# A ones column in V for the softmax sums, other PSUM banks for P and C, and a new order of all engines, in an eight-core transformer kernel

## The chip, the cores and the metric

One Trainium2 chip; the program runs on 8 of its cores, each with one of the 8 sequences of the batch, with no traffic between cores. The time is the device time of the slowest core in microseconds; lower is better. TensorE is PE in the profile, VectorE DVE, ScalarE ACT, GpSimd POOL, and SyncE (SP) issues most of the DMAs.

## The reference

One full attention with a post layer norm, then a stack of 6 layers (windowed attention and a gated feed-forward part, both with residuals), then a last layer norm. All data is f32. Per core 256 tokens, 128 features, 16 heads of 64.

```
x = layernorm(x + attention(x))          # softmax over 256 keys, biases on q, k, v
for i in range(6):
    q, k, v = split(shift_tokens(x) @ Wqkv[i])
    q = rotary(l2norm(q) * q_scale[i]);  k = rotary(l2norm(k) * k_scale[i])
    sim = where(mask, -max, 8 * q @ k.T)         # windows of 32 queries, 64 keys
    x = softmax(sim) @ v @ Wo[i] + x             # = (exp(sim - m) @ v) / sum(exp(sim - m))
    h = (layernorm(shift_tokens(x)) * g + b) @ W1[i] + b1
    x = h[a] * gelu(h[gate]) @ W2[i] + b2 + x
x = layernorm(x0 + x)                            # x0: what went into the stack
```

## The kernel before

**Tiling.** Activations are kept transposed (features on partitions). The 256 tokens are two tiles of 128, t = 0 and 1. In a layer every tile goes through: four projections of 512 columns for Q and K (`project_qk`, L715) and two for V (`project_v`, L724); squares, rotary products and norms on ScalarE, VectorE and GpSimd (L947, L1174 to L1182, L561, L572); turns of q and k by matmuls with the identity (`turn`, L730) and copies out of PSUM by ScalarE (`store_qk`, L956 and L964); a mask matmul and 16 score matmuls for each half of the heads (`mask` L743, `score` L754); `maxima` (L1198), `shift` (L1204) and `exp` (L970); a turn of P (L730) and its copy (`store_turned`, L976); `weigh` (L773), 16 matmuls for a half; `norm_context` (L1222); a turn and copy of C, the context; `project_out` with WO (L790); `residual` (L1228); the layer norm, which is a centring matmul (`deviations`, L693), `square_dev` with a square, a logarithm and an exponential on ScalarE (L926 to L930), three small steps on VectorE (`dev_step`, L1131 to L1138), `normal` (L1145), a turn (`turn_xn`, L697) and `gain` (L1233, it makes xg); then `up` with W1 (L799), GELU, `hidden` (L1240) and `down` with W2 (L805). Tile 1 follows tile 0 by a part of a layer, so that one tile's softmax stands beside the other's layer norm.

**Sums of the softmax.** `sum_weights` adds the 64 exponentials of each head on VectorE, `recip_sums` takes the reciprocal, and `norm_context` multiplies what `weigh` left in PSUM by it. There are 4 halves in a layer (2 tiles, 2 halves), 24 in all:

```
nc.vector.tensor_reduce(sums[t][:, at], looks(P[t][...]), AX.X, ALU.add)           # L1210
nc.vector.reciprocal(rinv[t][:, at], sums[t][:, at])                               # L1215
nc.vector.tensor_tensor(heads(context[t][...]), heads(psAB[t][h][:, :]), rinv...)  # L1222
```

**PSUM.** Each tile has four banks of 512 f32 columns: psA and psB (projections, scores of half 0 and 1, then what `weigh` writes for the same half, then W1), psT (turns of q, k, C) and psC (V projections, turns of P, WO, centring, turned xn, W2).

**V.** `weigh` needs, for the queries of a window, two windows of V as 64 rows. So ScalarE copies the projected V to `V[t]` (`store_v`, L940), and SyncE's queue then lays overlapping blocks of 64 rows into `Vw[t]` by DMAs: 6 for tile 0 (`lay_out_v`, L517) and 10 for tile 1 (L517, L519 and `cross_v`, L506). `weigh` waits for all of its tile.

**First attention.** It goes through 8 pairs of heads: `project1` (L601) for q and k of a pair, `values1` (L612) for V of 8 heads, `score_pair1` (L622), `exp_head1` on ScalarE (L876), the context and the output product. The value bias is brought in as one row, spread over all partitions by a matmul with ones, `spread_vb` (L606), copied to SBUF by ScalarE (`store_vb`, L869) and added on VectorE (`store_v1`, L1046). `max_head1`, `recip1_head` and `scale_v1` are VectorE's part, `halve_consts` makes bf16 copies of the identity and the band, and GpSimd makes the six rotary tables (L557) after the last scaling of V.

**What sets the order.** Each engine runs in the order in which its code is written. In the layers that comes from tables of beats: for each operation, for the first, middle and last layers (`stage`), each tile and each half there is a number, and `over_beats` walks one count of time for all engines (8000 beats a layer, tile 1 set back by LAG), so a smaller number stands earlier. SyncE's queue is written by the same walk (LAY_OUT_V, CROSS_V, and LOAD_WQKV and LOAD_REST for the weights of later layers); the weights of layers 0 and 1 are loaded ahead of the walk, in the kernel's first lines (L475 to L503, `load_wqkv` L486). The order in the first attention is written out by hand.

## Time and profile before

| what | us |
|---|---|
| median of 2 runs (302.04 to 303.26) | 302.65 |
| the profiled execution's own time | 304.01 |
| its span (first to last instruction of the slowest core, core 2) | 302.2 |
| spans of the eight cores | 298.9, 299.7, 302.2, 302.0, 300.9, 297.7, 299.3, 297.5 |
| granted TensorE clock of them, mean | 0.997, 0.996, 0.985, 0.984, 0.984, 0.996, 0.996, 0.996 |
| busy: TensorE, VectorE, ScalarE, GpSimd | 274.5 (91%), 226.8 (75%), 215.0 (71%), 132.5 (44%) |

Busy time is summed over the whole span, in which the stages have different limits, so the windows by stage say more. The granted clock is a share of full speed; 1.00 is 2.4 GHz. "Idle before, releaser" says how long an engine stood before an instruction and what ended it. The page and the views are of core 2 where no other core is named.

### The profile page before, as it was taken

The page shows a single profiled execution, that of the slowest core. Times are in us where ns is not written, and L with a number is a line of the kernel's source. Part 1 is how long each engine was busy: PE and PEld are TensorE (multiplying, and loading weights), DVE is VectorE, ACT ScalarE, POOL GpSimd, SP SyncE. Part 2 cuts the span into 40 slices and gives each one's busy share as a digit, 9 for nine tenths or more (in the row PEclk, how much of TensorE's full clock was granted, in tenths as well). Part 3 has the DMA queues.
Part 4 walks back from the last instruction along what each step waited for, and adds up shares of the span by engine and source line. Part 5 has one row for each costly group of instructions (what it writes and reads, how often), then busy time and mean ns, then how long its engine had stood idle before and what let it go on. Part 6 is the DMA issues. An engine that isn't in the chain of part 4 may idle for free.

```text
span 302.2 us, 7484 instructions; the slowest of 8 cores (297.5 to 302.2 us)
## 1 busy us (share of the span) xinstructions
PE 274.5 (91%) x2778; PEld 193.8 (64%) x2796; DVE 226.8 (75%) x540; ACT 215.0 (71%) x527; POOL 132.5 (44%) x137
## 2 busy tenths in 40 slices
PE   8999999688799998999998999979999899988983
PEld 7655574377675577665687565867557775557872
DVE  3387548894559996699967789867899669997456
ACT  3589627986359985599866698766997569796453
POOL 9400185982016762067740278601677206782000
PEclk9999999999689999999999999999999999999998
DMA  7999300099000447602568006473042300285000
GB/s 148 306 314 280 120 2 0 20 195 234 8 3 0 105 125 160 186 2 72 149 155 223 3 6 151 142 177 126 0 123 73 81 2 0 62 218 113 2 0 17
DMA packets 17894, 31.00 MB, mean 103 GB/s; under 512 B 2881, under 2 KB 4673, under 8 KB 17858
## 3 DMA queue, kind: packets, MB, share of 16 engines
q1 hardware_dynamic: 17712, 30.48, 39.1%
q8 instruction: 22, 0.36, 0.6%
q14 instruction: 14, 0.11, 0.1%
q10 hardware_dynamic: 146, 0.04, 0.1%
HBM read 19.37 MB, written 0.13 MB: 65 GB/s over the span
## 4 chain that ended last, share of the span: by engine, by line
PE 63%; DVE 13%; ACT 9%; SPq 5%; issue 4%; DMA 3%; POOL 1%; DVEq 0%; ACTq 0%
PE psT L730 8%; PE psA L715 5%; PE psC L724 5%; PE psC L790 4%; PE psB L773 4%; PE psC L805 4%; SPq L517 3%; PE psB L715 3%; PE psA L799 3%; DMA Vw<-arena 3%; PE psC L730 3%; PE psA L754 3%; PE psC L632 3%; PE psB L799 3%; DVE arena L1174 2%
## 5 line engine op out<-in xcount | busy, mean ns | idle before, releaser
L561 POOL TENSOR_TENSOR arena<-arena 128x512 f32<-128x512 f32 x48 | 60.9, 1274 | 67.5 <-DVE arena L1176 67.5
L572 POOL TENSOR_TENSOR arena<-arena,rn 128x512 f32<-128x512 f32 x48 | 50.0, 1043 | 30.8 <-DVE rn L1193 29.8
L730 PE MATMUL psT<-ident,arena 128*128 128x128 f32 x288 | 43.1, 278 | 3.4 <-POOL arena L572 2.7
L730 PEld LDWEIGHTS psT<-ident,arena 128*128 128x128 f32 x288 | 33.3, 142 | 15.3 <-issue 9.1
L856 ACT ACT_TABLE_LOAD x25 | 32.1, 1283 | 3.0 <-DVE arena L1030 2.6
L964 ACT COPY kT<-psT 64x512 f32<-64x512 f32 x48 | 27.9, 580 | 4.8 <-PE psT L730 4.6
L1182 DVE TENSOR_REDUCE n<-arena 128x8 f32<-128x512 f32 x48 | 31.2, 676 | 0.0
L715 PE MATMUL psA<-wqkv,XS 128*128 128x512 f32 x48 | 25.5, 614 | 0.3 <-DVE XS L1154 0.3
L947 ACT ACTIVATE arena<-psA 128x512 f32<-128x512 f32 x24 | 14.4, 598 | 16.0 <-PE psA L715 14.9
L715 PE MATMUL psB<-wqkv,XS 128*128 128x512 f32 x48 | 25.2, 606 | 0.0
L790 PE MATMUL psC<-arena,rest 128*128 128x128 f32 x192 | 24.7, 280 | 0.2 <-ACT arena L976 0.2
L724 PE MATMUL psC<-wqkv,XS 128*128 128x512 f32 x48 | 24.7, 596 | 0.2
L790 PEld LDWEIGHTS psC<-arena,rest 128*128 128x128 f32 x192 | 23.1, 191 | 1.0 <-ACT arena L976 0.5
L970 ACT ACTIVATE arena<-arena 128x512 f32<-128x512 f32 x24 | 15.1, 628 | 11.7 <-DVE arena L1204 11.6
L1174 DVE TENSOR_TENSOR arena<-psA,tables 128x512 f32<-128x512 f32 x24 | 16.4, 683 | 6.5 <-ACT arena L947 6.5
L976 ACT COPY arena<-psT 128x512 f32<-128x512 f32 x24 | 14.1, 590 | 7.9 <-PE psT L730 7.8
L557 POOL TENSOR_TENSOR tables<-rotary,scales 128x512 f32<-128x512 f32 x6 | 7.4, 1278 | 25.7 <-DVE Vs L1064 25.7
L976 ACT COPY arena<-psC 128x512 f32<-128x512 f32 x24 | 13.9, 583 | 6.6 <-PE psC L730 6.5
L1210 DVE TENSOR_REDUCE sums<-arena 128x8 f32<-128x512 f32 x24 | 16.2, 680 | 2.4 <-ACT arena L970 2.2
L956 ACT COPY arena<-psT 128x512 f32<-128x512 f32 x24 | 13.9, 578 | 5.6 <-PE psT L730 5.6
L773 PE MATMUL psA<-Vw,arena 128*32 128x128 f32 x384 | 13.0, 275 | 4.7 <-DMA Vw<-arena 2.4
L1174 DVE TENSOR_TENSOR arena<-psB,tables 128x512 f32<-128x512 f32 x24 | 16.3, 680 | 0.3
(121 smaller groups left out, 595.3 us busy)
## 6 DMA issues: line engine op xcount, KB each, us to landing
wqkv<-wqkv_dram SPq DMA_DIRECT2D x36, 256.0 KB, 5.1
Vw<-arena SPq DMA_DIRECT2D x72, 128.0 KB, 2.4
rest<-rest_dram SPq DMA_DIRECT2D x12, 256.0 KB, 6.1
rest<-rest_dram SPq DMA_DIRECT2D x6, 341.0 KB, 7.9
Vw<-arena SPq DMA_DIRECT2D x24, 64.0 KB, 2.4
rest<-rest_dram SPq DMA_DIRECT2D x6, 192.0 KB, 5.0
scales<-scales_dram SPq DMA_DIRECT2D x1, 768.0 KB, 12.6
arena<-vw_dram SPq DMA_DIRECT2D x2, 256.0 KB, 7.0
```

The lines of the kernel that those rows point to most:

```text
L561: nc.gpsimd.tensor_tensor(qs[t][j], qs[t][j], qc[t][j % 2], ALU.add).then_inc(added[t], 1)
L572: nc.gpsimd.tensor_tensor(heads(qs[t][j]), heads(qs[t][j]), rn[t][:, HALF_HEADS * j:HALF_HEADS * j + HALF_HEADS].unsqueeze(2) .to_broadcas ...
L715: nc.tensor.matmul(psAB[t][j % 2][:, :], XS[:, l, tokens(t)], wqkv[:, l % 2, at:at + HALF], start=True, stop=True).then_inc(proj_done[t], 1)
L724: nc.tensor.matmul(psC[t][:, :], XS[:, l, tokens(t)], wqkv[:, l % 2, at:at + HALF], start=True, stop=True).then_inc(projv_done[t], 1)
L730: mm = nc.tensor.transpose(bank[:, 128 * c:128 * c + 128], source[:, 128 * c:128 * c + 128], ident[:, :])
L773: mm = nc.tensor.matmul(heads(psAB[t][h][WINDOW * i:WINDOW * i + WINDOW, 128 * c:128 * c + 128]), PT[t][:, HALF_PAIRS * h + c, WINDOW * i: ...
L790: mm = nc.tensor.matmul(psC[t][:, 0:128], rest[:, l % 2, WO + DIM * c:WO + DIM * c + DIM], cT[t][:, c, :], start=c == 0, stop=c == PAIRS - 1)
L856: nc.scalar.preload_act_table_set(name)
L964: last = nc.scalar.copy(kT[t][rows, chunks, a, front[t]:front[t] + PARTS], source[rows])
L976: nc.scalar.copy(dst, bank[:, :].rearrange("p (c t) -> p c t", t=PARTS)).then_inc(stored, 1)
L1174: nc.vector.tensor_tensor(heads(qc[t][j % 2]), heads(bank[:, :]), cos.unsqueeze(1).to_broadcast([PARTS, HALF_HEADS, HEAD]), ALU.mult).then ...
L1182: nc.vector.tensor_reduce(n2[t][:, HALF_HEADS * j:HALF_HEADS * j + HALF_HEADS], heads(squares[t][j % 2]), AX.X, ALU.add).then_inc(summed[t ...
```

## The change

**Ones column.** A head takes `VCOLS` = 65 columns in `V` and `Vw`: 64 values and a 1. GpSimd sets `V[t]` to ones once (`set_ones`), and `store_v` writes the 64 only. So each weighing matmul gives, for two heads, 130 columns, and every 65th is the sum of the weights. `sum_weights` is gone; `recip_sums` reads the column from PSUM, with `pv_done`. The columns of V in Wqkv are permuted on the host (`order`) so that `store_v` reads PSUM in the order in which it writes. The V copies are rows of 260 numbers (`VHALF`).

**Banks.** psA and psB of a tile are now one tensor `psAB[t]` of two banks, psT and psC are `psTC[t]`. Half 0 is weighed into both banks of psAB (260 columns each), and waits for both shifts, half 1 into both banks of psTC. P0 is turned in psT, P1 in psC, C0 and C1 in psA; WO goes to psB.

**Value bias.** `spread_vb`, `store_vb` and the row are gone; two DMAs from SyncE's queue with `partition_broadcast` fill `vb`.

**Start.** The initial loads have a new order, and the loads of layers 0 and 1 and the constants are mixed (the rotary table is the 24th, the second half of `vw` the 14th). GpSimd clears each buffer with its own semaphore and makes the tables without waiting for the end of the first attention. `lay_out_v` waits for `pv_done` of either tile. The written order of the first attention is new on all engines.

**Order in the layers.** Nearly every number in the beat tables is new; of them one stands here, the others read alike.

```diff
@@ tables
-TURNED_IN_C = ("P0", "P1")
-TURNED = ("q0", "k0", "q1", "k1", "C0", "C1"), ("q0", "k0", "q1", "k1", "C0", "C1")
+TURNED = "q0", "k0", "q1", "k1", "P0"
 CENTRE = (
-    (5160, 6840),
-    (7424, 6736),
-    (9240, 7368))
+    (14927, 14987),
+    (14589, 15139),
+    (16140, 14186))
@@
-            if name in TURNED_IN_C:
-                return psC[t], turned_c[t], turn_c_stored[t], len(TURNED_IN_C) * l + TURNED_IN_C.index(name)
-            return psT[t], turned[t], turn_stored[t], len(TURNED[t]) * l + TURNED[t].index(name)
+            if name == "P1":
+                return psC[t], turned_p[t], turn_p_stored[t], l
+            if name in ("C0", "C1"):
+                return psA[t], turned_c[t], turn_c_stored[t], 2 * l + int(name[1])
+            return psT[t], turned[t], turn_stored[t], len(TURNED) * l + TURNED.index(name)
@@ block.sync
+            def load_vb(h):
+                sp.dma_start(vb[:, HALF * h:HALF * h + HALF], d["vb"][HALF * h:HALF * h + HALF].partition_broadcast(PARTS)).then_inc(vb_in[h], 16)
@@
             load_qkw(0)
+            load_x()
             load_qkw(1)
             load_values(0)
             load_qkw(2)
+            load_const(0)
             load_qkw(3)
+            load_wqkv(0, 3)
+            load_vb(0)
...
+            load_wqkv(0, 0)
             load_values(1)
...
@@ def lay_out_v(l, t)
-                sp.wait_ge(cleared, 1)
-                if t == 0:
-                    need(sp, pv_done[0], 2 * l)
+                sp.wait_ge(values_cleared, t + 1)
+                need(sp, pv_done[t], 2 * l)
                 sp.wait_ge(v_stored[t], 2 * l + 2)
...
-                        sp.dma_start(Vw[t][at:at + LOOK, i - 1 + t, a], V[t][WINDOW * (i - 1):WINDOW * (i + 1), a]).then_inc(v_in[t], 16)
+                        sp.dma_start(Vw[t][at:at + LOOK, i - 1 + t, :, a], V[t][WINDOW * (i - 1):WINDOW * (i + 1), a].rearrange("p b c e -> p b (c e)")).then_inc(v_in[t], 16)
@@ block.gpsimd
-            pool.wait_ge(consts_in, 16 * 4)
-            pool.wait_ge(scales_in, 16)
-            pool.wait_ge(vs1, 2 * PAIRS)
+            clear_values(0)
+            set_ones(0)
...
+            make_tables(0)
...
@@ block.tensor
-            def spread_vb(h):
-                pe.wait_ge(vb_in, 16)
-                nc.tensor.matmul(psAB[1][h][:, :], warm[:, :], vb_row[:, HALF * h:HALF * h + HALF], start=True, stop=True).then_inc(vb_spread, 1)
@@ def weigh
                 pe.wait_ge(v_in[t], 16 * V_LOADS[t] * (l + 1))
+                if h == 0:
+                    pe.wait_ge(shifted[t], 2 * l + 2)
                 pe.wait_ge(stored, n + 1)
+                banks = (psAB, psTC)[h][t]
...
@@ def project_out
-                    mm = nc.tensor.matmul(psC[t][:, 0:128], rest[...], cT[t][:, c, :], start=c == 0, stop=c == PAIRS - 1)
+                    mm = nc.tensor.matmul(psB[t][:, 0:128], rest[...], cT[t][:, c, :], start=c == 0, stop=c == PAIRS - 1)
@@ block.scalar
-            def store_vb(h):
-                act.wait_ge(vb_spread, h + 1)
-                nc.scalar.copy(vb[:, HALF * h:HALF * h + HALF], psAB[1][h][:, :]).then_inc(vb_stored, 1)
...
-                nc.scalar.copy(V[t][:, :, HALF_PAIRS * h:HALF_PAIRS * h + HALF_PAIRS, :].rearrange("p a c e -> p c a e"), ...)
+                nc.scalar.copy(V[t][:, :, h, :, 0:HEAD], psC[t].rearrange("p (a c e) -> p a c e", a=2, e=HEAD)).then_inc(v_stored[t], 1)
@@ block.vector
-            def sum_weights(l, t, h):
-                at = slice(HALF_HEADS * h, HALF_HEADS * h + HALF_HEADS)
-                dve.wait_ge(exped[t], 2 * l + h + 1)
-                nc.vector.tensor_reduce(sums[t][:, at], looks(P[t][:, HALF * h:HALF * h + HALF]), AX.X, ALU.add).then_inc(sums_done[t], 1)
+            def weighed(t, h):
+                return (psAB, psTC)[h][t][:, :, 0:VHALF].rearrange("p g (k e) -> p g k e", e=VCOLS)
@@ def recip_sums
-                dve.wait_ge(sums_done[t], 2 * l + h + 1)
-                nc.vector.reciprocal(rinv[t][:, at], sums[t][:, at]).then_inc(recip_done[t], 1)
+                dve.wait_ge(pv_done[t], 2 * l + h + 1)
+                nc.vector.reciprocal(rinv[t][:, at].rearrange("p (g k) -> p g k", g=2).unsqueeze(3), weighed(t, h)[:, :, :, HEAD:HEAD + 1]).then_inc(recip_done[t], 1)
```

**Three places in the order.** The line numbers in the rows of after are those of the changed kernel.

TensorE at the start of the first attention, before (L601 projects q and k of a pair, L606 spreads the value bias, L612 projects V, L622 scores):

```order
L601 MATMUL psA<-arena 128x256 x2
L606 MATMUL psA<-arena,warm 128x512
L601 MATMUL psC<-arena 128x256 x2
L622 MATMUL psT<-arena 128x256 x4
L612 MATMUL psB<-arena 128x512
L601 MATMUL psA<-arena 128x256 x2
L606 MATMUL psB<-arena,warm 128x512
L612 MATMUL psB<-arena 128x512
```

The same place after (L658 projects, L667 is V, L675 scores):

```order
L658 MATMUL psAB<-arena 128x256 x2
L658 MATMUL psTC<-arena 128x256 x2
L667 MATMUL psAB<-arena 128x512
L658 MATMUL psAB<-arena 128x256 x2
L658 MATMUL psTC<-arena 128x256 x2
L675 MATMUL psTC<-arena 128x256 x4
L675 MATMUL psAB<-arena 128x256 x4
```

The spreading matmuls are gone, and four pairs are projected before the first scores, where two stood; two pairs are then scored in a row.

TensorE in a middle layer, where tile 0 comes out of its attention, before. In it, L790 is WO, L730 a turn (psT: keys of tile 1; psC: P), L693 centring, L743 and L754 mask and scores of half 1 of tile 1, L773 its weighing, L697 the turn of xn and L799 W1 of tile 0:

```order
L790 MATMUL psC<-arena,rest 128x128 x8
L730 MATMUL psT<-ident,arena 128x128 x4
L730 MATMUL psC<-ident,arena 128x128 x4
L693 MATMUL psC<-centre,XR 128x128
L743 MATMUL psB<-band_h,ident_h 128x512
L754 MATMUL psB<-kT,arena 32x128 x16
L773 MATMUL psA<-Vw,arena 32x128 x16
L697 MATMUL psC<-ident,xn 128x128
L799 MATMUL psA<-xg,rest 128x128 x2
```

The same place after: L847 is WO, L783 a turn, L708 centring, L797 and L807 mask and scores, L712 the turn of xn, L831 the weighing, L856 W1:

```order
L847 MATMUL psAB<-arena,rest 128x128 x4
L783 MATMUL psTC<-ident,arena 128x128 x4
L847 MATMUL psAB<-arena,rest 128x128 x4
L708 MATMUL psTC<-centre,XR 128x128
L797 MATMUL psAB<-band_h,ident_h 128x512
L807 MATMUL psAB<-kT,arena 32x128 x16
L783 MATMUL psTC<-ident,arena 128x128 x4
L712 MATMUL psTC<-ident,xn 128x128
L831 MATMUL psAB<-Vw,arena 32x130 x16
L856 MATMUL psAB<-xg,rest 128x128 x2
```

The two halves of WO (eight matmuls in a row before) now have a turn between them, the turn of keys ahead of the second scores stands before the second half of WO, and the centring stands right behind it. W1 keeps its place behind the first weighing.

VectorE at the same place, before. L1222 is the normalised context, L1198 and L1204 maxima and shift (psA: half 0 of tile 1, psB: half 1), L1228 the residual of tile 0, L1210 the sums of weights, L1131 to L1138 the deviation steps, L1145 `normal`, L1215 the reciprocal:

```order
L1222 TENSOR_TENSOR arena<-psB,rinv 128x512
L1198 TENSOR_REDUCE nm<-psA 128x8
L1204 TENSOR_TENSOR arena<-psA,nm 128x512
L1228 TENSOR_TENSOR XR<-psC,XS 64x128 x2
L1210 TENSOR_REDUCE sums<-arena 128x8
L1131 TENSOR_SCALAR spread<-var 128x1
L1135 TENSOR_SCALAR rdev<-rdev,spread 128x1
L1215 RECIPROCAL rinv<-sums 128x8
L1138 TENSOR_SCALAR rdev<-rdev 128x1
L1198 TENSOR_REDUCE nm<-psB 128x8
L1145 TENSOR_SCALAR xn<-psC,rdev 128x128
```

The same place after: L1279 the reciprocal, L1285 the context, L1291 the residual, L1264 and L1270 maxima and shift, L1137 to L1144 the deviation steps, L1151 `normal`:

```order
L1279 RECIPROCAL rinv<-psTC 128x8
L1285 TENSOR_TENSOR arena<-psTC,rinv 128x512
L1291 TENSOR_TENSOR XR<-psAB,XS 64x128 x2
L1264 TENSOR_REDUCE nm<-psAB 128x8
L1270 TENSOR_TENSOR arena<-psAB,nm 128x512
L1137 TENSOR_SCALAR spread<-var 128x1
L1141 TENSOR_SCALAR rdev<-rdev,spread 128x1
L1144 TENSOR_SCALAR rdev<-rdev 128x1
L1264 TENSOR_REDUCE nm<-psAB 128x8
L1151 TENSOR_SCALAR xn<-psTC,rdev 128x128
L1270 TENSOR_TENSOR arena<-psAB,nm 128x512
```

The residual of tile 0 moved ahead of the maxima and shift of tile 1's half 0, and the reduction L1210 is gone.

## Rows read from the trace of the kernel before

**Rows 1.** The page, its first line

```profile
span 302.2 us, 7484 instructions; the slowest of 8 cores (297.5 to 302.2 us)
```

**Rows 2.** Windows: us, each engine busy (x instructions), granted clock, DMA share, GB/s

```profile
5.00:39.50 34.50, 34.50 (x192) 20.63 (x191) 18.87 (x56) 24.85 (x90) 8.76 (x5) 1.00 0.80 241
...
44.20:84.20 40.00, 33.13 (x343) 23.24 (x347) 28.50 (x62) 27.58 (x61) 19.00 (x20) 0.92 0.39 87
...
124.27:164.36 40.09, 37.59 (x420) 26.62 (x423) 33.03 (x77) 30.76 (x71) 19.15 (x20) 1.00 0.47 121
...
244.70:302.20 57.50, 48.33 (x526) 36.06 (x529) 42.14 (x105) 37.20 (x89) 19.10 (x20) 0.98 0.23 54
```

**Rows 3.** Timeline, TensorE, middle layer: start, us, instruction, [idle before <- releaser]

```profile
154.64 2.05 PE L790 MATMUL psC<-arena,rest 128*128 128x128 f32 x16
...
157.40 0.47 PE L693 MATMUL psC<-centre,XR 128*128 128x128 f32 x2
158.48 1.08 PE L754 MATMUL psB<-kT,arena 128*32 128x128 f32 x32 [0.61 <-ACT kT L964]
159.91 1.08 PE L773 MATMUL psA<-Vw,arena 128*32 128x128 f32 x32 [0.34 <-ACT arena L976]
...
161.87 0.93 PE L799 MATMUL psA<-xg,rest 128*128 128x128 f32 x6 [0.59 <-DVE xg L1233]
...
164.36 1.00 PE L805 MATMUL psC<-hid,rest 128*128 128x128 f32 x6
```

**Rows 4.** Timeline, TensorE, layer 0, slowest core

```profile
44.22 1.10 PE L715 MATMUL psA<-wqkv,XS 128*128 128x512 f32 x2 [0.25 <-DVE XS L1154]
...
55.15 0.60 PE L730 MATMUL psT<-ident,arena 128*128 128x128 f32 x4 [2.45 <-POOL arena L572]
...
77.23 1.13 PE L773 MATMUL psA<-Vw,arena 128*32 128x128 f32 x32 [1.98 <-DMA Vw<-arena]
...
83.69 1.44 PE L805 MATMUL psC<-hid,rest 128*128 128x128 f32 x6
```

**Rows 5.** The same on a core that keeps its clock

```profile
44.03 1.10 PE L715 MATMUL psA<-wqkv,XS 128*128 128x512 f32 x2 [0.25 <-DVE XS L1154]
...
75.66 1.08 PE L773 MATMUL psA<-Vw,arena 128*32 128x128 f32 x32 [0.60 <-DMA Vw<-arena]
...
80.09 1.00 PE L805 MATMUL psC<-hid,rest 128*128 128x128 f32 x6
```

**Rows 6.** Windows, layer 0, slowest core

```profile
79.00:81.00 2.00, 1.74 (x8) 1.74 (x9) 1.40 (x3) 0.42 (x2) 0.00 (x0) 0.50 0.00 0
```

**Rows 7.** Timeline, SyncE's queue, layer 0

```profile
58.52 3.73 SPq L517 DMA_DIRECT2D Vw<-arena  x6
62.42 2.42 SPq L486 DMA_DIRECT2D wqkv<-wqkv_dram  x5
```

**Rows 8.** Groups by shape: busy us, mean ns of one, idle before

```profile
L1210 DVE TENSOR_REDUCE sums<-arena 128x8 f32<-128x512 f32 x24 | 16.2, 680 | 2.4 <-ACT arena L970 2.2
...
L606 PE MATMUL psA<-arena,warm 128*128 128x512 f32 x2 | 1.3, 720 | 0.0
```

**Rows 9.** Timeline, VectorE, middle layer

```profile
156.73 0.59 DVE L1228 TENSOR_TENSOR XR<-psC,XS 64x128 f32<-64x128 f32 x2 [1.48 <-PE psC L790]
...
160.81 0.68 DVE L1204 TENSOR_TENSOR arena<-psB,nm 128x512 f32<-128x512 f32 x1
```

**Rows 10.** Timeline, ScalarE, middle layer

```profile
158.36 0.28 ACT L926 ACTIVATE csq<-psC 128x128 f32<-128x128 f32 x1
```

**Rows 11.** DMA issues: KB each, us to landing

```profile
arena<-qkw_dram SPq DMA_DIRECT2D x1, 256.0 KB, 6.1
```

**Rows 12.** Timeline, ScalarE, first attention

```profile
9.90 0.48 ACT L876 ACTIVATE arena<-psT,nm 128x256 f32<-128x256 f32 x1 [2.06 <-DVE nm L1051]
...
35.27 0.49 ACT L876 ACTIVATE arena<-psB,nm 128x256 f32<-128x256 f32 x1
```

**Rows 13.** Timeline, TensorE, last stretch

```profile
288.06 0.46 PE L693 MATMUL psC<-centre,XR 128*128 128x128 f32 x2 [1.18 <-issue]
```

More of the change, by code:

```diff
@@ L920, in _ @@
             store_ctx1(7)
[L922 to L934 removed]
+            square_dev(0, 0)
+            square_dev(0, 1)
             def store_v(l, t, h):
@@ L1282, in last_beats @@
                 if s == LAST_SUM[t]:
[L1283 to L1286 removed]
+                    last_sum(t)
                 if s in LAST_DEV_STEPS[t]:
```

684 lines of the change are left out of this document (370 added, 314 removed), and 54 rows, old and new, of tables (ADD, NORM_STEPS, PROJECT_QK, ROTATE).

## The prediction

> **What bounds the kernel now.** I read the page's first line first: the slowest core's span is 302.2 us, the fastest one's 297.5 [rows 1]. All do the same work, so the slowest has a loss of its own. The windows by stage come next [rows 2]. In the first attention TensorE is busy for 34.50 of 34.50 us. Layer 0 takes 40.00 us with 33.13 busy and a mean clock of 0.92. A middle layer takes 40.09 us with 37.59 busy. The last stretch takes 57.50 us with 48.33 busy. VectorE is busy 33.03 us of a middle layer. So the middle layers are bound by TensorE, and only its 2.5 us of gaps per layer can be won or lost by order; work taken from VectorE pays only where VectorE is what a gap waits for.
>
> Where are these gaps? In the timeline of TensorE in a middle layer [rows 3] three stand together, where tile 0 is in its layer norm and tile 1 in its softmax: 0.61 us before the second scores of tile 1 (wait for its turned keys), 0.34 before its first weighing (wait for turned P), 0.59 before W1 of tile 0 (wait for xg). In layer 0 the slowest core waits 1.98 us for the V copies before tile 1's first weighing [rows 4], a good core 0.60 us [rows 5]. After it the granted clock of the slowest core falls from full speed (2.4 GHz) to half (1.2 GHz): 0.50 in the window from 79 to 81 us [rows 6]; the good core stays at full speed. The V copies of tile 0 were followed on SyncE's queue by five weight loads of 256 KB before those of tile 1 [rows 7].
>
> All sums are made against the profiled execution, 304.01 us with a span of 302.2. The two unprofiled runs have a median of 302.65, so I take the difference off that.
>
> **The change part by part.**
>
> Sums by a column of ones. 24 VectorE reductions of 680 ns go, 16.2 us in all or 2.7 per layer [rows 8]; the reciprocals stay but now wait for the weighing and read PSUM. None of the three big gaps above waits for a reduction of the sums, so the removal alone is worth nothing on the path. The wait costs a little: after weighing half 0 of tile 0, a reciprocal (some 0.2), a normalising product (0.69) and the turn of C0 must follow, and only one turn (0.5) lies beside them. I get 0.15 us per layer. Reading 8 values from PSUM at a stride is not in the trace; bound: 0 to 0.15 us more each, and 0.05 taken. The 130 columns instead of 128 in 64 matmuls per layer lie between nothing and 2/128 of their 4.0 us, 0.06; I take 0. The V copies carry 130 KB in twice as many runs. Their issues stay at some 0.6 us (3.73 for six), since weight loads of 128 rows are issued in 0.48 (2.42 for five) [rows 7]; I take no change, at most 1 us later, and tile 1's copies have about 4 us of slack in a middle layer.
>
> Middle layers, new order: the term that decides. I walked one layer of the new order by hand, with start-to-start times and durations of the middle layer. Up to the weighing of tile 0 nothing on TensorE moves by over 0.1 us. Then:
> - Both halves of WO for tile 0 ran together, 154.64 to 156.69 [rows 3]. They start 0.14 later for the wait above, and one turn (0.44) now stands between them, so the residual on VectorE goes from 156.73 [rows 9] to some 157.3 and the centring matmul from 157.40 [rows 3] to some 157.9. Nothing stands between WO and centring now: a gap of some 0.7 us, the residual's time.
> - The turn of the last keys came earlier, so the second scores of tile 1 lose their 0.61 us wait and start at 158.42, not 158.48.
> - The deviation chain on ScalarE started at 158.36, behind key copies [rows 10]. It may now start at 158.44, and ends at 159.37. The first exponential of tile 1 was ahead of it; it is now behind it, because maxima and shift of that half stand behind the residual on VectorE. So it starts at 159.37, ends at 160.0; turn of P 160.15 to 160.75; copy to 161.4.
> - The first weighing now also needs both shifts done, since it overwrites both banks. The second shift ran 160.81 to 161.49 [rows 9] and comes 0.08 later. Either way the weighing starts at 161.63, not 159.91 [rows 3]. TensorE is idle for some 1.3 us between 158.4 and 161.6.
> - W1 of tile 0 is now queued behind that weighing (1.01): 162.64 for 161.87. Behind it, two turns and W2 are TensorE-bound: W2 starts at 165.01 for 164.36 [rows 3].
> So W2 to W2 is 40.7 to 40.8 us, +0.65 per layer, over four layers +2.6. Bounds: -0.8 per layer if the walk overstates the new waits and the three old gaps close halfway, +1.2 if the walk's stalls all add to the old ones: -3.2 to +4.8.
>
> Layer 0. No weight load stands between the V copies any more, all initial loads being ahead of them. On the slowest core, first projection to W2 of tile 0 took 39.5 us (44.22 to 83.69) [rows 4], on the good core 36.1 (44.03 to 80.09) [rows 5]. Walking the new order, where turns of tile 0's keys come 2 us earlier but scores only 0.5, the copies of tile 1 land at about 31.1 us and the weighing starts at 31.9; W2 starts at 35.6. That is -3.9 us on the slowest core, of which 1.4 is the longer wait and some 2 the half clock. On the good core it is -0.5. Bounds: -3.9 to 0, since another core may keep a wait. The skill's page "TensorE: Matmul & The Clock Gate" (Part 1) says that the throttled state is the default and that activity releases it. The trace agrees in kind (1.98 us without work, then half clock), though the same core had stood for 2.45 us before 55.15 us [rows 4] and kept its clock. By this rule the new gaps in the middle layers speak against the change; that is rival 2.
>
> First attention. Four matmuls that spread the value bias go (two of them 720 ns in the mean [rows 8]; with their pipelining 1.9 us for the four), as do two copies on ScalarE. But the new order puts four projections before the first scores, and the load of pairs 2 and 3, issued fifth at 2.57 us as now, needs 6.1 us [rows 11], so it lands at 8.7 us. The first exponential moves from 9.90 [rows 12] to about 12.4. From there ScalarE must do 16 pairs of exponentials (0.91 each, 14.6), five projections' copies (3.8) and six context copies (1.6), 20 us, plus idle time: VectorE's store of the third value product waits for a load that now comes 14th (about 16.7 us) and holds back a maximum behind it by 2 us, and halving the constants waits for the rotary table, now 24th, for 0.8. I come to 36.2 for the last exponential against 35.6 [rows 12]: +0.5. The layer norm then gains 0.25 by finishing tile 0 first. Net +0.25, bounds -2 to +2. The six table products on GpSimd move from the end of the attention into it, beside VectorE. The skill's "GPSIMD Engine Reference" (SBUF interfaces) says GpSimd contends with VectorE instructions of two SBUF inputs; the scaling of V is one. By that rule up to 2 us would be added, inside these bounds; no row here has the two side by side.
>
> Last stretch. Three of the four weight loads that stood before tile 1's V copies are now issued earlier, but its first weighing must wait for both shifts, and starts some 0.6 us later. Behind that, centring of tile 1 stood for 1.18 us [rows 13], because its residual was queued behind a deviation step of tile 0; both residuals now precede all deviation steps, and tile 1 is centred 0.9 us earlier; I take 0.8 for the end. Bounds -2 to +1.
>
> Sum: +0.25 - 3.9 + 2.6 - 0.8 = -1.85 us. Checked from the good core: 297.7 + 0.25 - 0.5 + 2.6 - 0.8 = 299.3, and the slowest of eight without a clock fall lay some 1 us above; 302.2 - 1.85 gives 300.35. Predicted time: 302.65 - 1.85 = 300.8 us.
>
> **Rivals.**
> 1. The middle layers get shorter. The cover of 2.7 us less VectorE work and the early turn of keys close the gaps before the weighing, and copies start earlier than I put them. Against it: the weighing's wait for both shifts is a chain that I can follow row by row. At -0.8 per layer: 302.65 + 0.25 - 3.9 - 3.2 - 0.8 = 295.0. If only half of that, 296.6. Chance 0.27.
> 2. Slower: the clock falls in the middle layers. In my walk TensorE stands for 0.7 and 1.3 us within 5 us, where three gaps of 1.54 us in all [rows 3] did not lower it. If it falls there as on the slowest core in layer 0, which lost 39.5 - 36.1 = 3.4 us, of which 1.4 was waiting, 2 to 3 us are lost in each of four layers: 300.8 + 8 to 12 = 309 to 313. It decides in the windows after centring of tile 0: any granted clock under 1.00 there. Chance 0.09.
> 3. The fall in layer 0 stays, or comes elsewhere once (the new order has gaps of 0.5 to 1.3 us there too): 300.8 + 2.5 = 303.3. Chance 0.14.
> 4. The forecast, between 298 and 302.5: 0.5.
>
> **How the numbers follow.** Rivals 1 and 3 lie within 8 of 10 if the range runs from 295.0 to 305.0; outside are part of rival 1 and all of rival 2. Faster by over 2% means below 296.6: nearly all of rival 1, 0.24. Slower by over 2%, above 308.7: rival 2, 0.08. The rest, 0.68, is within 2%, about what a measurement of this kernel can tell from no change.
>
> **What would show it.** Right: no half clock in layer 0 on any core and the wait for V copies gone; W2 to W2 of tile 0 at 40.5 to 41.0 us; a gap of 0.7 us before centring of tile 0; the first weighing of tile 1 released by the second shift or the copy of P; the last exponential at about 36 us. Wrong: a middle layer under 40 us, or one with a clock under 1.00, or a first attention that ends over 1 us earlier.

## The result and the profile after

The change is slower: 324.79 us median (320.26 to 327.38, 11 runs) against 303.77 (302.04 to 304.52, 10 runs). The ratio is 1.061, 95% interval 1.057 to 1.066; some executions of every kernel here run at a lower clock on one die, and all ratios leave them out, so this one is smaller than the quotient of the two medians. The forecast was 300.8 us, range 295.0 to 305.0; both the sign and the range missed.

The page's first line after [rows 1], and the windows by stage [rows 2] on the slowest core, core 3 (columns as there: us, each engine busy, granted clock, DMA share, GB/s):

```profile
span 319.5 us, 7476 instructions; the slowest of 8 cores (313.1 to 319.5 us)
```

```profile
5.00:39.50 34.50, 26.57 (x131) 15.50 (x131) 17.55 (x39) 18.49 (x67) 11.76 (x10) 0.92 0.85 256
...
54.20:91.04 36.84, 31.87 (x346) 20.29 (x344) 28.66 (x57) 27.34 (x60) 19.14 (x20) 1.00 0.23 59
91.04:135.07 44.03, 39.61 (x422) 28.14 (x423) 33.87 (x74) 31.22 (x70) 19.16 (x20) 0.96 0.36 97
135.07:177.10 42.03, 37.92 (x424) 26.35 (x423) 33.05 (x73) 31.46 (x71) 19.15 (x20) 1.00 0.39 109
261.28:319.50 58.22, 48.40 (x531) 35.70 (x529) 40.93 (x101) 39.02 (x90) 19.08 (x20) 0.98 0.16 42
```

The reader is to see two things. In the first attention TensorE, which had no gap before, is busy for 26.57 of 34.50 us. And in a middle layer VectorE is busy for 33.05 us, as before (33.03), although 2.7 us of reductions are gone: something else on VectorE has become longer.

By the starts of the first projection and of each layer's W2 of tile 0:

| stage | before, core 2 | after, core 3 | moved | forecast |
|---|---|---|---|---|
| start to first projection | 44.22 | 54.29 | +10.1 | +0.25 |
| layer 0 | 39.47 | 36.75 | -2.7 | -3.9 |
| layers 1 to 4 | 161.01 | 170.24 | +9.2 | +2.6 |
| from there to the end | 57.50 | 58.22 | +0.7 | -0.8 |
| span | 302.2 | 319.5 | +17.3 | -1.85 |

**Where the first attention waits.** TensorE, core 3:

```profile
20.07 1.73 PE L667 MATMUL psAB<-arena 128*128 128x512 f32 x2 [2.27 <-DMA arena<-vw_dram]
...
36.16 1.08 PE L685 MATMUL psTC<-arena,Vs 128*64 128x256 f32 x8 [3.22 <-DVE Vs L1130]
```

VectorE:

```profile
13.54 0.69 DVE L1112 TENSOR_TENSOR arena<-psAB,arena 128x512 f32<-128x512 f32 x1 [1.54 <-DMA arena<-vb_dram]
...
31.09 0.23 DVE L1104 CAST ident_h<-ident 128x128 bf16<-128x128 f32 x1
31.23 2.66 DVE L1105 CAST band_h<-band 128x1024 bf16<-128x1024 f32 x1
33.81 1.34 DVE L1130 TENSOR_TENSOR Vs<-arena,rinv 128x128 f32<-128x128 f32 x1
```

GpSimd:

```profile
31.14 1.30 POOL L591 TENSOR_TENSOR tables<-rotary,scales 128x512 f32<-128x512 f32 x1 [22.74 <-DMA rotary<-rotary_dram]
```

DMA issues after (KB each, us to landing):

```profile
arena<-vb_dram SPq DMA_DIRECT2D x2, 256.0 KB, 10.2
...
rotary<-rotary_dram SPq DMA_DIRECT2D x1, 256.0 KB, 12.2
```

So the second half of vw lets its product start at 20.07, the rotary table lands at 31.1, and the same table releases both the casts on VectorE and GpSimd's products. These then run side by side: the band's cast takes 2.66 us, a scaling of V 1.34.

The eight cores differ in the first of these and agree in the second. On cores 1, 2, 4 and 7 TensorE has no wait for vw (that product starts at 16.2 to 17.8 us); on the other four it waits 0.83 to 2.75 us. But on all eight it stands 2.15 to 5.71 us for a scaling of V behind the casts. On core 4, VectorE and then TensorE:

```profile
29.73 0.23 DVE L1104 CAST ident_h<-ident 128x128 bf16<-128x128 f32 x1 [4.10 <-DMA rotary<-rotary_dram]
```

```profile
32.84 1.97 PE L685 MATMUL psTC<-arena,Vs 128*64 128x256 f32 x8 [5.33 <-DVE Vs L1130]
```

After such waits TensorE also ran at half clock for a time, on every core: the mean from 5 to 39.5 us is 0.90 to 0.95, where before it was 1.00. On core 3:

```profile
20.00:25.00 5.00, 4.93 (x12) 2.74 (x14) 1.85 (x5) 1.02 (x4) 0.00 (x0) 0.66 1.01 343
```

**Where a middle layer got longer.** Groups by shape (busy us, mean ns of one), after, then before:

```profile
L1259 DVE SCALAR_TENSOR_TENSOR rn<-guess 128x16 f32<-128x16 f32 x24 | 13.1, 547 | 0.3
L1256 DVE SCALAR_TENSOR_TENSOR guess<-guess,n 128x16 f32<-128x16 f32 x24 | 9.6, 401 | 0.2
```

```profile
L1193 DVE SCALAR_TENSOR_TENSOR rn<-guess 128x16 f32<-128x16 f32 x24 | 4.1, 174 | 0.3
L1190 DVE SCALAR_TENSOR_TENSOR guess<-guess,n 128x16 f32<-128x16 f32 x24 | 4.0, 170 | 2.9 <-ACT guess L987 2.9
```

These are the two norm steps (`norm_step`) on 16 numbers a partition. They grew by 14.6 us in all, which is 90% of the 16.2 us of reductions [rows 8] that went. Why, one sees by laying VectorE and GpSimd of one layer side by side (after, core 3):

```profile
143.04 0.16 DVE L1256 SCALAR_TENSOR_TENSOR guess<-guess,n 128x16 f32<-128x16 f32 x1
143.56 0.87 DVE L1259 SCALAR_TENSOR_TENSOR rn<-guess 128x16 f32<-128x16 f32 x1
...
151.07 1.26 DVE L1259 SCALAR_TENSOR_TENSOR rn<-guess 128x16 f32<-128x16 f32 x1
...
156.84 0.71 DVE L1256 SCALAR_TENSOR_TENSOR guess<-guess,n 128x16 f32<-128x16 f32 x1
```

```profile
143.14 1.26 POOL L618 TENSOR_TENSOR arena<-arena 128x512 f32<-128x512 f32 x1 [0.46 <-DVE arena L1242]
...
151.03 1.27 POOL L618 TENSOR_TENSOR arena<-arena 128x512 f32<-128x512 f32 x1 [0.55 <-DVE arena L1242]
155.01 2.51 POOL L618 TENSOR_TENSOR arena<-arena 128x512 f32<-128x512 f32 x2
```

Each long step ends where GpSimd's sum of rotary products ends: 144.43 and 144.40, 152.33 and 152.30, 157.55 and 157.52. Three of the eight steps of a layer are held in this way, 2.3 us in all. TensorE waits behind the first of them for xn (first row); the second row is its wait for both shifts ahead of tile 0's first weighing:

```profile
145.00 0.33 PE L712 MATMUL psTC<-ident,xn 128*128 128x128 f32 x1 [0.76 <-DVE xn L1151]
...
161.44 1.09 PE L831 MATMUL psAB<-Vw,arena 128*32 128x130 f32 x32 [0.53 <-DVE arena L1270]
```

### The profile page after: what moved, and what is told of

Read it like the earlier page. It is cut to its first block, busy times and chain, and to the rows that moved or that the text cites. A ratio compares the mean times of both kernels' runs of the same rounds, so it can differ in the third digit from the quotient of the medians.

```text
span 319.5 us, 7476 instructions; the slowest of 8 cores (313.1 to 319.5 us)
## 1 busy us (share of the span) xinstructions
PE 277.8 (87%) x2792; PEld 192.0 (60%) x2792; DVE 230.4 (72%) x515; ACT 218.9 (69%) x526; POOL 135.2 (42%) x139
## 4 chain that ended last, share of the span: by engine, by line
PE 47%; DVE 26%; SPq 7%; ACT 6%; issue 6%; DMA 4%; POOL 1%; ACTq 0%; DVEq 0%; POOLq 0%
PE psAB L847 6%; PE psAB L856 6%; PE psAB L768 5%; PE psTC L783 5%; DVE arena L1240 4%; PE psAB L831 4%; DMA rotary<-rotary_dram 4%; DVE arena L1242 4%; PE psTC L831 4%; PE psAB L807 3%; PE psAB L783 3%; DVE nm L1264 3%; DVE arena L1270 3%; DVE guess L1256 2%; PE psTC L862 2%
## 5 line engine op out<-in xcount | busy, mean ns | idle before, releaser
L768 PE MATMUL psAB<-wqkv,XS 128*128 128x512 f32 x96 | 49.6, 616 | 2.3 <-DVE arena L1242 2.3
L783 PE MATMUL psTC<-ident,arena 128*128 128x128 f32 x288 | 43.9, 280 | 4.6 <-ACT arena L1024 2.6
L783 PEld LDWEIGHTS psTC<-ident,arena 128*128 128x128 f32 x288 | 32.5, 142 | 20.1 <-issue 16.5
L999 ACT ACTIVATE arena<-psAB 128x512 f32<-128x512 f32 x48 | 28.5, 597 | 11.6 <-PE psAB L768 11.4
L1240 DVE TENSOR_TENSOR arena<-psAB,tables 128x512 f32<-128x512 f32 x48 | 32.7, 682 | 2.6 <-ACT arena L999 2.1
L1242 DVE TENSOR_TENSOR arena<-psAB,tables 128x512 f32<-128x512 f32 x48 | 32.5, 678 | 0.0
L1018 ACT COPY kT<-psTC 64x512 f32<-64x512 f32 x48 | 27.8, 580 | 3.9 <-PE psTC L783 3.8
L807 PE MATMUL psAB<-kT,arena 128*32 128x128 f32 x768 | 25.8, 275 | 0.7 <-ACT kT L1018 0.7
L777 PE MATMUL psTC<-wqkv,XS 128*128 128x512 f32 x48 | 24.7, 595 | 0.2 <-ACT V L993 0.2
L807 PEld LDWEIGHTS psAB<-kT,arena 128*32 128x32 f32 x768 | 19.9, 109 | 8.1 <-ACT kT L1018 5.2
L847 PE MATMUL psAB<-arena,rest 128*128 128x128 f32 x192 | 24.3, 276 | 0.0
L847 PEld LDWEIGHTS psAB<-arena,rest 128*128 128x128 f32 x192 | 23.0, 192 | 0.0
L856 PE MATMUL psAB<-xg,rest 128*128 128x128 f32 x144 | 20.1, 294 | 2.7 <-DVE xg L1298 2.6
L856 PEld LDWEIGHTS psAB<-xg,rest 128*128 128x128 f32 x144 | 17.6, 189 | 4.7 <-DVE xg L1298 3.9
L1264 DVE TENSOR_REDUCE nm<-psAB 128x8 f32<-128x512 f32 x24 | 16.4, 685 | 4.6 <-PE psAB L807 4.5
```

Of the source, the lines that this page charges most:

```text
L768: nc.tensor.matmul(psAB[t][:, j % 2, :], XS[:, l, tokens(t)], wqkv[:, l % 2, at:at + HALF], start=True, stop=True).then_inc(proj_done[t], 1)
L783: mm = nc.tensor.transpose(bank[:, 128 * c:128 * c + 128], source[:, 128 * c:128 * c + 128], ident[:, :])
L807: mm = nc.tensor.matmul(looks(psAB[t][WINDOW * i:WINDOW * i + WINDOW, h, 128 * c:128 * c + 128]), qT[t][:, HALF_PAIRS * h + c, WINDOW * i: ...
L847: mm = nc.tensor.matmul(psB[t][:, 0:128], rest[:, l % 2, WO + DIM * c:WO + DIM * c + DIM], cT[t][:, c, :], start=c == 0, stop=c == PAIRS - 1)
L856: mm = nc.tensor.matmul(psAB[t][0:m, 1 - k, 128 * c:128 * c + 128], rest[:, l % 2, at:at + m], xg[t][:, :], start=True, stop=True)
L999: nc.scalar.activation(squares[t][j % 2], psAB[t][:, j % 2, :], ACT.Square).then_inc(squared[t], 1)
```

## The experiments

"First" is the start of the first projection of layer 0 over the eight cores, "middle" a layer from W2 to W2 of tile 0 at a clock of 1.00. The ratio is to before on the same chip; swap_new has none, and that of before_loads is from its second comparison. For old_order, "middle" is of the only two layers at a clock of 1.00.

| kernel | ratio, 95% interval | first, us | middle, us |
|---|---|---|---|
| before | 1 | 43.2 to 44.9 | 40.1 |
| the change | 1.061 (1.057 to 1.066) | 49.6 to 54.3 | 42.0 |
| loads_first | 1.031 (1.023 to 1.040) | 45.7 to 48.5 | 42.0 |
| tables_late | 1.043 (1.035 to 1.052) | 48.3 to 50.8 | 42.0 |
| loads_tables | 1.027 (1.017 to 1.037) | 44.8 to 47.0 | 42.0 |
| first_old | 1.035 (1.030 to 1.040) | 42.6 to 47.0 | 42.0 |
| old_order | 1.108 (1.097 to 1.119) | 51.3 to 55.4 | 42.5, 42.6 |
| swap_new | none | 49.5 to 53.9 | 41.8 |
| sums_new | 1.023 (1.020 to 1.027) | 43.5 to 44.9 | 42.05 |
| all_old | 1.021 (1.018 to 1.024) | 43.0 to 47.2 | 41.1 |
| pool_order | 1.030 (1.023 to 1.037) | 50.4 to 54.8 | 40.3 |
| sums_pool | 1.001 (0.997 to 1.005) | 43.3 to 44.9 | 40.35 |
| fixed | 1.005 (1.001 to 1.009) | 43.2 to 47.5 | 40.3 |
| before_adds | 1.044 (1.036 to 1.051) | 43.4 to 46.0 | 43.9 |
| before_loads | 0.988 (0.977 to 0.999) | 43.6 to 46.7; 43.7 to 50.9 | 40.1 |
| before_vb | 1.005 (1.000 to 1.009) | 43.8 to 48.6 | 40.1 |

### The first attention

**loads_first**

```diff
-            load_wqkv(0, 3)
-            load_vb(0)
-            load_rest(0, 1)
...
+            load_vb(0)
+            load_vb(1)
+            load_lw()
+            load_values(1)
+            load_const(0)
...
```

> Edit: the changed kernel, with its initial loads in the order of before (what the first attention and the constants need ahead of all layer weights; the value bias behind the last q and k load). Theory: the 10 us that the first attention lost come from data that lands late (value bias at 13.5 us, second half of vw at about 20, rotary table at 31), so layer 0's first projection moves from 54.3 to 45 to 47 us and the time falls by 7 to 9 us. Rival: the new written order and the table products of GpSimd beside VectorE cause it; then the first projection stays above 50 us.

The loads are the largest part. The ratio falls by 0.030, some 9 us, the upper end of the theory; the first projection comes at 45.7 to 48.5 us, so up to 1.5 us later than it said. In this order GpSimd's products wait for the scales (till 33.03 us on core 4), so the band's cast is over before them and takes 0.68 to 0.69 us on all cores, and the clock from 5 to 39.5 us is 1.00 on all: the loads, the neighbours and the clock are not independent causes.

**tables_late**

```diff
                     pool.wait_ge(scales_in, 16)
+                    pool.wait_ge(vs1, 2 * PAIRS)
...
```

(GpSimd's last clearings also move ahead of the tables.)

> Edit: the changed kernel, with GpSimd's rotary tables made after the last scaling of V in the first attention, as before; its loads stay in the new order. Theory: late data is the main cause, and GpSimd beside VectorE only makes the band's cast 2.66 instead of 0.69 us and some scalings 1.3 instead of 0.3; the first projection moves by 3 to 5 us (54.3 to 50), the waits for vw and the rotary table stay. Rival (GpSimd is the main cause): it moves by 7 us or more. Rival (contention costs nothing on the path): under 1 us.

As the theory had it: the slowest core's first projection moves by 3.5 us, to 50.8, and the casts still wait for the rotary table (till 31.28 us on core 4), but the band's takes 0.69 us again:

```profile
31.42 0.69 DVE L1106 CAST band_h<-band 128x1024 bf16<-128x1024 f32 x1
```

**loads_tables** is both edits.

> Edit: both of the last two (loads as before, tables after the first attention). If the two causes add, the first projection comes at 44 to 45.5 us, as before (44.2), and the written order of the first attention costs under 1 us; if the written order matters as well, it comes 1 us or more later than 45.5. If the loads alone did it, this is no faster than loads_first.

44.8 to 47.0: earlier than either, and on five of the eight cores within 45.2; so the written order costs up to 1 us there, and some cores have something else. In the ratio, 0.034 came back, not the 0.048 of the two edits apart: they overlap, and from loads_first alone (0.030) the interval doesn't tell it.

**first_old** adds the written order of before.

> Edit: loads_tables (the changed kernel with loads as before and tables after the first attention) with the written order of the first attention of before on TensorE, ScalarE and VectorE; the value bias still comes by DMA. Theory: the written order cost the rest, 47.0 against 44.2 for the first projection, so this comes at 43.5 to 44.5 us. Rival: the two value bias DMAs of 256 KB hold back the other loads; then it stays at 45.5 us or more.

Neither fits: 42.6 us on the best core, 47.0 on the worst. On core 4 TensorE stood for 3.35 us behind VectorE's addition of the value bias, whose DMA landed at 12.59; on core 0 it landed at 9.81. The old written order gave the slowest core nothing, and the ratio doesn't fall (1.035, for 1.027).

**before_vb** puts this one part of the change into the kernel before.

```diff
+            for h in range(2):
+                sp.dma_start(vb[:, HALF * h:HALF * h + HALF], d["vb"][HALF * h:HALF * h + HALF].partition_broadcast(PARTS)).then_inc(vb_in[h], 16)
-            def spread_vb(h):
-            def store_vb(h):
...
```

> Edit: the kernel before, with the value bias alone brought in as in the change: two DMAs that write one row of 512 numbers to all 128 partitions (256 KB each), behind the last q and k load; the spreading matmuls and copies are gone. Theory: they land at 10 to 13.5 us depending on the core and hold VectorE's first addition, so the first projection of layer 0, 43.2 to 44.9 us on the eight cores of before, comes at 42.5 to 47 us, with the slowest core 2 us later. Rival: the spread of first_old came from elsewhere (written order, GpSimd's clearing); then all cores stay within 42.5 to 45.

The rival is out, and the theory holds in kind: 43.8 to 48.6 us, with the slowest core 3.7 us later than that of before, for 2 forecast. VectorE waits for this DMA on every core, 0.9 to 4.19 us. On core 3:

```profile
12.73 0.69 DVE L1030 TENSOR_TENSOR arena<-psB,arena 128x512 f32<-128x512 f32 x1 [4.19 <-DMA arena<-vb_dram]
```

TensorE stands for 3.74 us behind that, and its mean clock from 5 to 40 us is 0.90. That the four matmuls saved are a gain shows on no core here (43.8 at best, for 43.2 in before), only on the best core of first_old (42.6). In the time it is 0.5% at most a loss that can be told from none (1.000 to 1.009).

### The layers

**old_order**: all beat tables of before, `RECIP` set to `NORM_CTX`.

> Edit: the changed kernel (ones column, new banks, its first attention) with the beat tables of before, the reciprocals set to the beat of the context product; no sums. Theory: the 1.9 us that each middle layer lost lie in the new order, most of it ahead of tile 0's first weighing, so with the old order W2 to W2 of tile 0 is 39.5 to 40.3 us and the time falls by 6 to 9 us. Rival: the structure costs it (two banks for a half, so the first weighing waits for both shifts, and the reciprocal waits for the weighing); then a middle layer is 41.5 us or more even in the old order.

The rival holds: 42.5 and 42.6 us in the two layers that ran at a clock of 1.00. In the other 30 of the eight cores' layers 1 to 4 the mean clock was 0.91 to 0.99, and they took 43.0 to 46.3 us; so much of the 1.108 is the clock. Before its first weighing of tile 1 TensorE stands for 2.05 us for the second shift (core 0):

```profile
176.21 1.10 PE L831 MATMUL psAB<-Vw,arena 128*32 128x130 f32 x32 [2.05 <-DVE arena L1270]
```

So with this pair of banks the old order is no way out.

**swap_new**: no wait for both shifts.

```diff
-                if h == 0:
-                    pe.wait_ge(shifted[t], 2 * l + 2)
                 pe.wait_ge(stored, n + 1)
-                banks = (psAB, psTC)[h][t]
+                banks = (psTC, psAB)[h][t]
...
```

> Edit: the changed kernel with its order, but half 0 is weighed into psT and psC and half 1 into psA and psB; P1 is turned in psA, C0 and C1 in psT, WO goes to psC. The first weighing no longer overwrites half 1's scores, so it doesn't wait for the second shift. Theory: that wait costs about 0.5 us at tile 0's and 0.3 at tile 1's first weighing, so a middle layer takes 41.0 to 41.5 us instead of 42.0. Rival: what bounds there is the order (the same engines are as late anyway); then it stays at 41.8 to 42.1.

41.8 us, at the rival's edge: the double wait costs 0.25 us in the new order, no more.

**sums_new**: everything of before, reductions and banks too, with the beat tables of the change.

> Edit: the kernel before (sums by VectorE, one bank for a half, its first attention and loads) with the beat tables of the change; each sum stands at the beat of its reciprocal. Theory: the new order was made for the ones column, and costs a kernel without it 2.7 us of VectorE's time a layer on top; a middle layer takes 42.5 to 44 us. Rival (the structure of ones column and banks costs the 1.9 us, the order is good): a middle layer takes 40.1 or less.

Neither: 42.05 us, the change's own number. TensorE's events in a layer lie within 0.3 us of those of the change, at W2 within 0.02. The new order alone costs the 1.95 us; ones column and banks together neither give nor take anything in it. The norm steps are as long (547 and 402 ns) as in the change.

**all_old**: ones column, banks of swap_new, order of before, value bias by DMA.

> Edit: ones column with the banks of swap_new, and order, loads and tables of before everywhere (value bias by DMA). Theory: with the double wait gone, the ones column costs nothing that the old order can't hide: a middle layer takes 39.6 to 40.3 us, the kernel 300 to 304 us on a chip where before has 303.8. Rival: the reciprocal behind the weighing and the turn of P1 behind shift 0 cost more than 24 reductions give; then a middle layer takes over 40.8 us and the kernel is 2% or more slower.

The rival: 41.1 us. In the order of before the ones column with these banks costs 1.0 us a layer, though the norm steps are short (173 and 176 ns). What adds up to it was not taken apart.

**pool_order**: one kind of move on GpSimd in the change (the middle layers' line of three).

```diff
...
-    ((9303, 9673, 9968, 11136), (9773, 9966, 10625, 11243)),
+    ((9303, 9675, 9968, 11138), (9773, 9968, 10625, 11243)),
...
```

> Edit: the changed kernel with one kind of move on GpSimd alone: where two sums of rotary products stood in a row ahead of the two scalings of a half, the second sum now stands behind the first scaling, as in tile 0 of before. Theory: VectorE's two small norm steps (two SBUF inputs) wait until a GpSimd sum beside them ends: they took 0.40 and 0.55 us in the mean instead of 0.17. With the sum out of the way both fall to about 0.17 to 0.25, and a middle layer falls from 42.0 to 40.3 to 41.0 us. Rival: they are long for another reason (their own input is late); then they stay at 0.4 to 0.55 us and the layer at 42. Second rival: they get short, but GpSimd's later scaling takes the gain; then 41.5 or more.

The theory holds. The steps fall to 230 and 259 ns in the mean, and a middle layer from 42.0 to 40.3:

```profile
L1256 DVE SCALAR_TENSOR_TENSOR guess<-guess,n 128x16 f32<-128x16 f32 x24 | 6.2, 259 | 1.4 <-ACT guess L1045 1.4
L1259 DVE SCALAR_TENSOR_TENSOR rn<-guess 128x16 f32<-128x16 f32 x24 | 5.5, 230 | 0.3
```

In a middle layer all eight steps take 0.16 to 0.17 us (core 6), and the gain lies where the change had lost: tile 0's first weighing starts 24.7 us after W2, for 26.4. The move also brings GpSimd's first scaling of a half 0.7 to 1.9 us earlier. No run separates that from the shorter steps, but in the change no wait of TensorE over 0.15 us in such a layer was for GpSimd.

**sums_pool** and **fixed** join what was found.

> Edit: sums_new (structure and first attention of before, beat tables of the change) with the same move on GpSimd. Theory: the layers fall as in pool_order; the kernel comes to 302 to 306 us on a chip where before has about 304. If the ones column is worth nothing, its middle layer is within 0.1 us of that of pool_order; if it is worth something once the norm steps are short, pool_order's layer is over 0.3 us shorter.

> Edit: the changed kernel (ones column, its banks, its layer order) with loads, tables and written first attention as in first_old, and the GpSimd move of pool_order. Theory: the losses add, so it comes at first_old's time less the layers' gain, some 305 to 308 us. Rival: what one takes away the other gives (clock, copies), and it stays above 310 us.

sums_pool equals before in time, and its middle layer (40.35) that of pool_order (40.34): the ones column is worth nothing with short norm steps too. fixed takes 306.9 us, as forecast, and comes at 1.005, so the causes found make up all but half a per cent of the 6.1.

**before_adds**: the opposite move in the kernel before.

```diff
-    ((-432, 112, 440, 1672), (-432, 1640, 4168, 4624)),
+    ((-432, -89, 440, 1559), (-432, 1640, 4168, 4479)),
```

> Edit: the kernel before with the opposite move: in tile 0 of the middle layers GpSimd's second sum stands ahead of the first scaling of a half. Theory: the norm steps of tile 0 now run beside a sum and are held, their mean rises from 0.17 to 0.25 us or more, and a middle layer takes 0.5 to 1.5 us more than 40.1. Rival (the length of the steps has another cause): they stay at 0.17 us and the layer changes by under 0.3 us.

The sign holds, the size doesn't: the second step rises from 174 to 355 ns, the first from 170 to 223, and a layer takes 43.9 us, 3.8 more, for 0.5 to 1.5. The hold (one step of 1.26 us) shows as a wait of 1.08 us before the turn of xn. GpSimd's scaling also comes one sum (1.27 us) later, and for it TensorE now stands 0.60 and 1.76 us in a layer (core 0), where it had no such wait before. So most of the 3.8 is the late scaling, and this run shows that the neighbour makes a step long, not what that alone costs.

```profile
L1193 DVE SCALAR_TENSOR_TENSOR rn<-guess 128x16 f32<-128x16 f32 x24 | 8.4, 355 | 0.3
```

```profile
136.54 0.33 PE L697 MATMUL psC<-ident,xn 128*128 128x128 f32 x1 [1.08 <-DVE xn L1145]
...
159.37 1.06 PE L730 MATMUL psT<-ident,arena 128*128 128x128 f32 x8 [1.76 <-POOL arena L572]
```

**before_loads**: the kernel before with the weight loads behind tile 1's V copies.

```diff
-LOAD_WQKV = (-1510, 293, 847, 1401, 1955, 2509)
+LOAD_WQKV = (4241, 4242, 4243, 4244, 4245, 4246)
```

> Edit: the kernel before, with all six Wqkv loads for layer l+2 behind tile 1's V copies on SyncE's queue, in every layer (LOAD_WQKV alone). Theory (the prediction's term for layer 0): on a slow core the wait of 1.98 us for the V copies comes from five weight loads of 256 KB ahead of them and brings the half clock; with them behind, no core waits over 0.6 us there and no clock falls, so layer 0 takes 35.5 to 36.3 us on every core (now up to 40.2), and the slowest core's span falls by 2 to 4 us. Rival: the waits stem from the copies' own landing time or from other cores' traffic; then some core still falls to half clock in layer 0 and the time moves by under 1 us.

Layer 0 takes 36.0 to 37.2 us on the eight cores (36.1 to 40.2 before), and the weighing of rows 4 has no wait any more, on any core (core 4):

```profile
75.62 1.06 PE L773 MATMUL psA<-Vw,arena 128*32 128x128 f32 x32
```

No core falls to half clock behind it, where three did in before. But "no clock falls" missed: cores 4 and 7, the two at 37.2 us, fell earlier in layer 0 (0.69 from 56 to 60 us on core 4, after a gap of 2.22 us), as the rival's first half had it. The comparison gave no ratio, and the kernel was run once more for its time:

> The kernel of before_loads once more, for a time against before, since the last comparison left only one undisturbed run of it. Theory: its eight cores took 35.9 to 37.3 us in layer 0 instead of 36.1 to 40.2, and the slowest core sets the time, so it is 0.5 to 1% faster than before. Rival: the slowest core is then one with a late start of the first attention (46.7 us seen once), and the ratio is within 0.3% of 1.

0.988, with an interval from 0.977 to 0.999, but this rests on two executions, 305.17 and 301.08 us, against eight of before. Three more took 307.6 to 307.8 us, with core 0 at 305.8 to 306.0; in the profiled one of them its first projection came at 50.9 us, as the rival had it. Of the eight of before, five had core 0 at 305.8 to 306.3 us as well. With these three counted the two medians are level (307.6 and 307.7). So the shorter layer 0 on the slow cores is shown, and a shorter time is not.

## Why the prediction was wrong

**First attention, +0.25 us forecast, +10.1 measured: the step that failed is when the data lands.** The text put the third value product's load at 16.7 us and VectorE's wait for the rotary table at 0.8 us. On four cores the first was right; on the slowest the load came at 20.0 us. The casts behind the table start at 26.8 to 31.2 us, after a wait of VectorE for it of 0 to 4.10 us. Both were judged by their place in the queue and by a landing time of before [rows 11], where the layer weights stood behind all of them. The value bias as two DMAs of 256 KB was not priced as a wait at all; before_vb and first_old show TensorE standing up to 3.74 us behind it. Nor was there a term for the clock here: on the slowest core it averaged 0.93 from 4 to 54 us, which is some 7 us at half clock and costs at most 3.5 us (an estimate: 50 us times 0.07). The text's sum for the last exponential is loose as well: its named terms add up to 35.2 us, it wrote 36.2, and took +0.5 for a difference of 0.6; the last one started at 45.4 us (core 3). The loads alone are worth 0.030 of the ratio's 0.061 (loads_first), which contains a part of the next cause and of the clock.

**GpSimd's table products beside VectorE: the right place, too small a price.** "Up to 2 us" was allowed in the first attention. The band's cast took 2.66 us for 0.69 and scalings up to 1.34 for 0.28, and TensorE stood 2.15 to 5.71 us behind them and the wait for the table; making the tables late gave back 0.018 of the ratio.

**Middle layers, +0.65 us each forecast, +1.95 measured: the step that failed is "Up to the weighing of tile 0 nothing on TensorE moves by over 0.1 us".** At that weighing TensorE is 1.6 us late (26.4 us after W2, for 24.8). The walk took each instruction's duration from before, 0.17 us for a norm step, and looked at TensorE, VectorE and ScalarE, but not at what GpSimd does beside a step. The new order lets GpSimd do both sums ahead of the scaling, so that one runs while the step is issued. pool_order takes this away (and brings the scalings forward) and leaves +0.26 us. From that weighing to W2, the part that was walked, the change lost 0.36 us where 0.65 had been forecast: mechanism right, size too large. The wait for both shifts was there (0.31 us at tile 1, 0.53 at tile 0, which the walk had not seen), and so was the gap ahead of centring (0.69 for 0.7). But sums_new, which has no double wait, is as slow, and swap_new, the change without it, is 0.25 us a layer faster.

**The reductions are worth nothing on the path: right**, and shown twice (sums_new against the change, sums_pool against pool_order). VectorE was not what bounded a layer.

**Layer 0, -3.9 us on the slowest core, -2.7 measured.** That the weight loads between the V copies led to the wait and the half clock of the slow cores was right: before_loads, which moves these loads alone, takes both away at this place, and the change has a clock of 1.00 from 54 to 89 us on all cores. But "the wait for V copies gone" missed. TensorE stands 1.15 to 1.68 us before tile 1's first weighing on every core, on six of them for the V copies, though no weight load stands between these any more:

```profile
87.08 1.09 PE L831 MATMUL psAB<-Vw,arena 128*32 128x130 f32 x32 [1.29 <-DMA Vw<-V]
```

So layer 0 takes 36.6 to 37.1 us on all cores, where the text had 35.6, and the good core of rows 5 (core 5) went from 36.1 to 36.7 us where a gain of 0.5 was forecast. Why the copies land late was not tried.

**The clock.** Rival 2, a fall in every middle layer, did not come: it was 1.00 from 135 to 261 us. A form of rival 3 did: on cores 1, 3 and 6 it fell once in layer 1, after TensorE had stood for 1.07 us, and layer 1 took 44.0 us instead of 42.5. The other five cores stood as long (1.07 or 1.08 us) at the same place and kept 1.00, so the length of one gap doesn't decide it. It also fell in the first attention, on all eight, as told above; no rival had that.

```profile
100.00:104.00 4.00, 2.42 (x10) 1.85 (x10) 3.51 (x8) 2.43 (x4) 2.59 (x3) 0.80 0.01 4
104.00:108.00 4.00, 4.00 (x20) 3.10 (x20) 2.54 (x8) 2.76 (x6) 1.25 (x2) 0.78 0.00 0
```

**Last stretch, -0.8 us forecast, +0.7 measured.** The centring of tile 1 does wait for 0.45 us instead of 1.18, as forecast. But tile 0's first weighing now waits 1.40 us for the second shift, where before it waited 0.49 for the copy of P, and more is lost there than won later. swap_new, which has the change's order without that wait, takes 57.6 to 57.7 us on seven cores, and sums_new 57.5 to 57.7 on all, where the change takes 58.1 to 58.2; the eight cores of before take 57.2 to 57.8. So the wait for both shifts costs some 0.5 us here, the greater part of the loss. The text had it at 0.6 at tile 1 and had not seen it at tile 0.

None of the four rivals named either large cause, and the one place where the contention was priced stayed inside the bounds; each walked the chain of before and asked what of it would go.

## What to carry to other kernels

When an order changes, lay the engines' new neighbours side by side, not only each engine's own queue: in these traces a small VectorE instruction with two inputs in SBUF cost what was left of GpSimd's instruction, and the cheapest instruction of a chain can cost the most. Before moving a load behind others, work out its landing from the bytes ahead of it on the rows of before, for the slowest core; everything that waits for one shared semaphore waits for the last of its loads. And work taken from an engine that no gap waits for is worth nothing, so any cost of the means decides.

## What the runs showed of the hardware

VectorE's norm steps (two inputs in SBUF, 16 numbers a partition) took 0.16 to 0.18 us alone and up to 1.26 beside a GpSimd sum, and ended within 0.03 us of it. Rotary products with one input in PSUM took 0.68 us at the same time, as ever, and reductions 0.68. A cast from f32 to bf16 went from 0.69 to 2.66 us beside GpSimd's table products. The Trainium skill's page "SBUF — State Buffer" (Who interferes with whom) has this as an exclusive lock: a VectorE instruction with two SBUF inputs contends with a GpSimd instruction that reads SBUF, a cast can too, one with a single SBUF input or a reduction does not. The trace agrees with each of the four. The prediction cited the rule on another page and applied it at one place of the kernel, not at all of them; by it, eight norm steps a layer, each with up to 1.1 us more beside a sum of 1.27 us, would have been a rival of its own with a bound of 9 us a layer.

The two DMAs that spread 2 KB each over 128 partitions (256 KB written) landed after 10.2 us in the median (the change, core 3), the first of them at 9.8 to 13.5 us of the span from core to core (first_old). In the kernel before, one row of 4 KB on ScalarE's queue and the spreading matmuls left VectorE no wait for the bias.
